# Attention scores from 32-row groups of TensorE's array, two units at a time

**Profile.** One profiled execution on the slowest core, in us unless ns is written; L12 is line 12 of the kernel. 1 busy time (PEld: TensorE's weight loads), 2 busy tenths in 40 slices (PEclk: granted clock), 3 DMA queues, 4 the chain that ended last, 5 costly groups with the idle time before them and its releaser, 6 DMA issues. The chain is left out here.

```text
span 1314.5 us, 22608 instructions
## 1 busy us (share of the span) xinstructions
PE 1053.0 (80%) x7224; PEld 642.3 (49%) x7224; DVE 802.4 (61%) x2358; ACT 561.2 (43%) x1728; POOL 352.9 (27%) x498
## 2 busy tenths in 40 slices
PE   4585959575546679999999999999999999995690
PEld 3473738372112345555555565555555555553360
DVE  5776777673223646577667667767666766775222
ACT  3323233321001145565566566557556655672110
POOL 0000000003133334532551452254245132200204
PEclk9696868677566789999999999999899999997696
DMA  7510002007995211110110110011011011100344
GB/s 247 161 53 0 20 0 100 0 20 218 263 248 142 87 29 33 40 33 11 43 42 6 36 42 23 19 42 42 0 42 42 10 32 42 32 10 5 92 148 148
DMA packets 38096, 85.53 MB, mean 65 GB/s; under 512 B 7682, under 2 KB 19748, under 8 KB 34596
## 3 DMA queue, kind: packets, MB, share of 16 engines
q1 hardware_dynamic: 30884, 70.84, 19.4%
q0 software_dynamic: 3200, 9.43, 2.4%
q10 hardware_dynamic: 3968, 4.72, 1.0%
HBM read 56.14 MB, written 12.06 MB: 52 GB/s over the span
## 5 line engine op out<-in xcount | busy, mean ns | idle before, releaser
L1027 ACT ACTIVATE pc<-bank,nm 128x128 f32<-128x128 f32 x1024 | 292.6, 375 | 200.3 <-DVE nm L1232 198.5
L1409 PE MATMUL bank<-kd,qT 128*128 128x512 f32 x512 | 284.9, 639 | 4.2 <-DMA kd<-kb 4.2
L1232 DVE TENSOR_REDUCE nm<-bank 128x4 f32<-128x512 f32 x256 | 176.5, 689 | 142.0 <-PE bank L1409 139.3
L1379 PEld LDWEIGHTS bank<-idn,pc 128*128 128x128 f32 x1024 | 124.7, 142 | 168.4 <-issue 109.2
L1379 PE MATMUL bank<-idn,pc 128*128 128x128 f32 x1024 | 157.0, 276 | 20.8 <-DVE pcT L1213 18.3
L125 POOL TENSOR_SCALAR onehot<-iota_t,idx1f 128x128 bf16<-128x128 f32 x256 | 149.4, 600 | 8.7 <-POOLq L957 4.5
L1227 DVE TENSOR_TENSOR bank<-bank,mk 128x512 f32<-128x512 f32 x128 | 89.3, 697 | 86.8 <-PE bank L1409 83.5
L898 POOL TENSOR_TENSOR rot<-qk,sinv 128x256 f32<-128x256 f32 x16 | 9.8, 612 | 374.7 <-ACT qk L986 374.7
L1391 PE MATMUL bank<-pcT,vv 128*32 128x128 f32 x2048 | 109.7, 286 | 0.4 <-DVE pcT L1213 0.4
L1409 PEld LDWEIGHTS bank<-kd,qT 128*128 128x128 f32 x512 | 77.5, 191 | 43.7 <-issue 38.6
L1290 PE MATMUL bank<-shared,onehot 128*128 128x256 bf16 x768 | 94.9, 279 | 3.5 <-PEq L605 2.7
(11 more groups left out here) (233 smaller groups left out, 1602.0 us busy)
## 6 DMA issues: line engine op xcount, KB each, us to landing
wgu<-in_w_gu SPq DMA_DIRECT2D x16, 1408.0 KB, 28.9
kd<-kb SPq DMA_DIRECT2D x128, 128.0 KB, 2.4
wd<-in_w_d SPq DMA_DIRECT2D x16, 704.0 KB
rows<-row SPq DMA_DIRECT2D x16, 160.0 KB, 1.8
rows<-zrow SPq DMA_DIRECT2D x20, 128.0 KB
X<-in_x SPq DMA_DIRECT2D x4, 512.0 KB, 5.4
shared<-in_ctx SPq DMA_DIRECT2D x4, 512.0 KB, 6.3
cT<-in_ctxT SPq DMA_DIRECT2D x16, 128.0 KB, 2.0
```

Source lines behind the costliest of these rows:

```text
L1027: last = sc.activation(pr[u % 4][:, h, :], score[u % 4][:, h * P:(h + 1) * P], ACT.Exp, bias=nm[:, u % 4, h:h + 1])
L1232: v.tensor_reduce(nm[:, u % 4, :], sp4, axis=AX.X, op=ALU.max, negate=True).then_inc(s["nm_ready"], 1)
L1379: last = t.transpose(trp[:, h * P:(h + 1) * P], pr[w % 4][:, h, :], idn[:, :])
L1409: t.matmul(score[u % 4][:, :], qT[p][:, c, :], kd[p][a][:, c, 4 * i:4 * i + 4, :], start=True, stop=True).then_inc(s["sc_ready"], 1)
```

**Old kernel.**

| | before |
|---|---|
| time, median of 3 runs | 1330.62 us (1316.96 to 1334.48) |
| span of the profiled execution | 1314.5 us |
| TensorE matmul busy | 1053.0 us (80%) |
| VectorE busy | 802.4 us (61%) |
| ScalarE busy | 561.2 us (43%) |
| GpSimd busy | 352.9 us (27%) |
| score matmuls (512 records) | 284.9 us busy |
| spreading of the keys | 128 transfers of 128 KB, 2.4 us from issue to landing |

**Task.**

```python
def _L1_xattn_ref(hidden_states, attention_mask, adapter, Wq, Wk, Wv, Wo, gate):
    ...
    q = q * cos + _rotate_half(q) * sin
    k = k * cos + _rotate_half(k) * sin
    scores = jnp.einsum('bhqd,bhkd->bhqk', q, k) * inv_sqrt_d
    scores = scores + attention_mask
    scores = jnp.maximum(scores, jnp.finfo(scores.dtype).min)
    w = jax.nn.softmax(scores.astype(jnp.float32), axis=-1).astype(q.dtype)
    attn_output = jnp.einsum('bhqk,bhkd->bhqd', w, v)
    ...
    a_scores = jnp.einsum('bhqd,bhkd->bhqk', q, a_k) * inv_sqrt_d
    a_scores = jnp.tanh(gate) * jax.nn.softmax(a_scores.astype(jnp.float32), axis=-1).astype(q.dtype)
    attn_output = attn_output + jnp.einsum('bhqk,bhkd->bhqd', a_scores, a_v)
    attn_output = attn_output.transpose(0, 2, 1, 3).reshape(bsz, q_len, hid)
    return attn_output @ Wo
```

**Change tried.** The scores of a unit are one matmul over the 32 partitions that hold its four heads, with `kb` itself as the moving operand; units u and u+1 (u even) use neighbouring 32-row groups and are issued one behind the other after one wait. `kd`, its clears and its transfers are gone; `kb` is double-buffered by batch parity, and GpSimd waits for the scores of the batch element before the last one rather than for transfers.

```diff
-            kb = [sb(f"kb{a}", [P, HC, 4, P], where=ph) for a in range(2)]
-            kd = [[sb(f"kd{p}{a}", [P, HC, 16, P], where=ph) for a in range(2)] for p in range(2)]
+            kb = [[sb(f"kb{p}{a}", [P, HC, 4, P], where=ph) for a in range(2)] for p in range(2)]
...
-                    def spread_keys(b, p):
-
-                        for a in (1, 0):
-                            sp.wait_ge(s["kb_ready"], b * 2 + 2 - a)
-                            for g in range(4):
-                                sp.dma_start(kd[p][a][32 * g:32 * g + 32, :, 4 * g:4 * g + 4, :], kb[a][32 * g:32 * g + 32, :, :, :]).then_inc(kd_in[p], 16)
...
-                    def keys(b, a, spread):
+                    def keys(b, p, a, scored):
...
-                            for p, n in spread:
-                                pool.wait_ge(kd_in[p], n)
+                            if scored is not None:
+                                pool.wait_ge(s["sc_ready"], scored)
                         for c in range(HC):
-                            gp.tensor_tensor(kb[a][:, c, :, :], kT[:, a, c, :].unsqueeze(1).to_broadcast([P, 4, P]),
+                            gp.tensor_tensor(kb[p][a][:, c, :, :], kT[:, a, c, :].unsqueeze(1).to_broadcast([P, 4, P]),
...
-                    for a in (1, 0):
-                        v.memset(kd[0][a][:, :, :, :], 0.0).then_inc(s["kd_zero"], 1)
...
-                    for a in (1, 0):
-                        v.memset(kd[1][a][:, :, :, :], 0.0).then_inc(s["kd_zero"], 1)
...
-                    def turn(b, p, loads, spread, has1, has2, end1, end2, first=False):
-                        pe.wait_ge(kd_in[p], spread)
+                    def scores(b, p, u):
+                        a, c, g = u // NM, u % NM // 4, u % 4
+                        rows = slice(32 * g, 32 * g + 32)
+                        t.matmul(score[g][:, :], qT[p][rows, c, :], kb[p][a][rows, c, :, :],
+                                 start=True, stop=True).then_inc(s["sc_ready"], 1)
+
+                    def turn(b, p, loads, has1, has2, end1, end2, first=False):
+                        pe.wait_ge(s["kb_ready"], b * 2 + 2)
                         for u in range(U):
 
-                            if u >= 4 or not first:
-                                pe.wait_ge(s["p_ready"], b * U + u - 3)
-                            a, c, i = u // NM, u % NM // 4, u % 4
-                            t.matmul(score[u % 4][:, :], qT[p][:, c, :], kd[p][a][:, c, 4 * i:4 * i + 4, :],
-                                     start=True, stop=True).then_inc(s["sc_ready"], 1)
+                            if u % 2 == 0:
+                                if u >= 4 or not first:
+                                    pe.wait_ge(s["p_ready"], b * U + u - 2)
+                                scores(b, p, u)
+                                scores(b, p, u + 1)
                             if u >= 3:
                                 transposes(b, u - 3, first)
```

More of the change, by code:

```diff
@@ L813, in build @@
             names = ["comb_ready", "comb_taken", "xc_ready", "xcT_ready", "xcT_sb", "qk_ready", "qk_sb", "ka_ready",
-                     "ka_sb", "v_ready", "v_sb", "rope_ready", "qkT_ready", "qkT_sb", "kb_ready", "kd_zero", "at_ready", "aT_ready", "aT_sb",
+                     "ka_sb", "v_ready", "v_sb", "rope_ready", "qkT_ready", "qkT_sb", "kb_ready", "at_ready", "aT_ready", "aT_sb",
                      "wo_ready", "wo_taken", "x4_ready", "x4T_ready", "x4T_sb", "lg_ready", "ln_ready", "e8_ready", "m_ready",
@@ L825, in build @@
             xn4_out = [sem(f"xn4_out{p}") for p in range(2)]
-            kd_in = [sem(f"kd_in{p}") for p in range(2)]
             score = pb[0:4]
@@ L866, in _ @@
                         sp.dma_start(w2s[q][:, :, :], w2[:, q, :, :]).then_inc(w2_in[q], 16)
-                    sp.wait_ge(s["kd_zero"], 2)
-                    spread_keys(0, 0)
-                    sp.wait_ge(s["kd_zero"], 4)
                     with sp.Fori(1, B // 2) as it:
                         load(it * 2, 0)
-                        spread_keys(it * 2 - 1, 1)
                         load(it * 2 + 1, 1)
-                        spread_keys(it * 2, 0)
-                    spread_keys(B - 1, 1)
                 @block.gpsimd
@@ L927, in scatter, with turn @@
                                                 bounds_check=SLOTS2 - 1, oob_is_err=False).then_inc(xn4_out[p], 16)
-                    def turn(b, p, has1, has2, end2, scattered, spread):
+                    def turn(b, p, has1, has2, end2, scattered, scored):
                         if has2:
@@ L938, in turn @@
                         if has1:
-                            keys(b + 1, 1, [(p, spread)])
-                            keys(b + 1, 0, [])
+                            keys(b + 1, 1 - p, 1, scored)
+                            keys(b + 1, 1 - p, 0, None)
                         if end2:
@@ L946, in _ @@
                     rope(0)
-                    keys(0, 1, [])
-                    keys(0, 0, [])
+                    keys(0, 0, 1, None)
+                    keys(0, 0, 0, None)
                     for b, has1, has2, end1, end2 in FIRST:
-                        turn(b, b % 2, has1, has2, end2, 0, 128)
+                        turn(b, b % 2, has1, has2, end2, 0, b * U if b else None)
                     pool.wait_ge(pool_done, did.n)
@@ L953, in _ @@
                     with pool.Fori(*LOOP) as b:
-                        turn(b, 0, True, True, True, b * 8, b * 64 + 128)
-                        turn(b + 1, 1, True, True, True, b * 8, b * 64 + 128)
+                        turn(b, 0, True, True, True, b * 8, b * U)
+                        turn(b + 1, 1, True, True, True, b * 8, b * U + U)
                         pool.wait_ge(pool_done, did.n)
@@ L958, in _ @@
                     for b, has1, has2, end1, end2 in LASTS + ENDS:
-                        turn(b, b % 2, has1, has2, end2, 16 * (b // 2), 128 * (b // 2 + 1))
+                        turn(b, b % 2, has1, has2, end2, 16 * (b // 2), b * U)
                     pool.wait_ge(pool_done, did.n)
@@ L1433, in _ @@
                     for b, has1, has2, end1, end2 in FIRST:
-                        turn(b, b % 2, 32 * ((b + 1) // 2 + 1), 128, has1, has2, end1, end2, b == 0)
+                        turn(b, b % 2, 32 * ((b + 1) // 2 + 1), has1, has2, end1, end2, b == 0)
                     with pe.Fori(*LOOP) as b:
-                        turn(b, 0, b * 16 + 32, b * 64 + 128, True, True, True, True)
-                        turn(b + 1, 1, b * 16 + 64, b * 64 + 128, True, True, True, True)
+                        turn(b, 0, b * 16 + 32, True, True, True, True)
+                        turn(b + 1, 1, b * 16 + 64, True, True, True, True)
                     for b, has1, has2, end1, end2 in LASTS:
-                        turn(b, b % 2, 32 * ((b + 1) // 2 + 1), 128 * (b // 2 + 1), has1, has2, end1, end2)
+                        turn(b, b % 2, 32 * ((b + 1) // 2 + 1), has1, has2, end1, end2)
                     for w in (13, 14, 15):
```

**Outcome.** Faster: a run takes 1.5% less time than it did.

| | before | after |
|---|---|---|
| time, median of 4 runs | 1328.02 us | 1298.03 us (1291.47 to 1300.37) |
| ratio | | 0.9849, 95% interval 0.9807 to 0.9892 |
| span of the profiled execution | 1314.5 us | 1297.3 us |
| mean granted TensorE clock over the span | 0.875 | 0.812 |
| TensorE matmul busy | 1053.0 us | 1035.5 us |

The kernel is 1.5% faster, 30 us by the medians; 108 us were forecast, and the time lies above the forecast's range of 1188 to 1268 us. The score matmuls lost 118 us of busy time, but TensorE as a whole lost only 17.5 us.

The account below looks back on a forecast made before the run. The prediction took TensorE to bound the attention stage. From 1330 us it took 108, made of 95 to 100 us in the stage and about 10 at its start, giving about 1222 us, range 1188 to 1268.

Parts of the forecast that it names:

- neighbouring row groups work side by side: Score products in the attention stage: a pair of units costs about 1.0 us in place of 1.94, 0.47 us less per unit.
- only one of a pair's four passes would be hidden: Score pairs: two passes of one unit hold the second unit back; about half the gain, about 1265 us.
- the row groups would run one after another: Score pairs: no gain from row groups, and the earlier wait for the exponential eats the start's 10 us; 1328 us.
- the clears and the wait for the spread keys: Start of the attention stage: two clears of 3.47 us and a TensorE wait of 4.22 us go, about 10 us.
- new waits: Chain of scores, maximum, exponential and transposes: waits take back some of at most 120 us, leaving 95 to 100 us.
- the freed time in the stage: Attention stage, 256 units: at most 120 us saved by pairing, counted as 95 to 100 us after waits.
- the forecast's own stretch of 150 us: Attention stage: the 150 us in which TensorE is busy 144 us, VectorE 103 and ScalarE 90.
- The spreading of the keys: Attention stage: TensorE waits 4.22 us for spread keys at the start; later the spreading is off the path.

**Why the prediction was right or wrong.**

**The main cause of the small gain.** The change freed TensorE as forecast, and the clock took most of it back. After the change TensorE stood at half clock for 174 us of the attention stage (from 485 us on), against 6.8 us before. In the middle of the stage a microsecond at half clock cost 0.41 us (a batch element took 47.94 us with 17.1 us of it and 42.39 us with 3.4); the last two batch elements, with 44 of the 174 us, lost about 12 us (89.8 us, where with twenty added products, at full clock, they took 78.2). Together this is 65 to 70 us. The profiled 1297.3 us less this is about 1230 us, an estimate, and the forecast was 1222. What shows the cause is that adding ten full-row products of no use per batch element, where TensorE waits for VectorE, brought the changed kernel from 0.985 to 0.952 of the time before, at full clock in most batch elements, while the same products made the old kernel slower, 1.017.

**Right: neighbouring row groups work side by side.** A unit is the scores of four heads, two passes of 512 columns; the change issues two units as a pair on neighbouring 32-row groups. The forecast put a pair at about 1.0 us; it took 1.06 us, and one 32-row unit issued singly took 1.05 us. The second unit of a pair costs next to nothing. The Trainium skill, page "TensorE: Matmul & The Clock Gate", section "Measured speedup vs the span model", has this too, with a measured speedup of 3.07 for four row tiles; here two gave 1.05 x 2 / 1.06 = 1.98, so the trace agrees for two, and no run here tried four. The forecast's rivals, in which only one of a pair's four passes would be hidden or the row groups would run one after another, are out. One part was credited to the wrong cause: two full-row units issued in a row held TensorE 1.71 us in place of 2 x 0.97, so about a quarter of the pair's saving needs no row groups.

**Partly right: the start.** About 10 us were forecast for the clears and the wait for the spread keys. The first score matmul came 7.3 us earlier, but 3.3 us of that lie ahead of the stage; from the first product of the stage to the first score matmul it took 32.9 us before and 28.8 us after, so about 4 us were saved.

**Slightly off: the waits.** The forecast expected the stage to be up to 120 us shorter and left 95 to 100 us of it after new waits, 6.1 us per batch element. At full clock a batch element would go from 46.3 to about 41.0 us, 5.3 us, or 85 us in 16, an estimate. The forecast rested on VectorE being busy 2.0 of 2.4 us per unit, and that was an average: at the head of a batch element VectorE is busy 3.5 of 4 us and TensorE waits, and elsewhere TensorE is full and VectorE waits.

**Wrong: the step that failed.** The forecast priced the freed time in the stage at 95 to 100 us. It took every duration from rows at a granted clock of 0.98 to 1.00 and assumed, without saying so, that the clock stays there when score matmuls fill 32 of 128 rows and TensorE has less to do. What the runs showed in its place is a clock at half for 174 us, which took 65 to 70 us back. None of the forecast's rivals was about the clock; they were about the array, and the pair's 1.06 us puts them out. The old trace carried the warning. In its own stretches with TensorE less busy, the clock was 0.82 (390 to 550 us, busy 125 of 160 us) and 0.67 (1190 to 1220 us, busy 11 of 30 us):

```profile
390.00:550.00 160.00, 125.39 (x819) 66.64 (x812) 81.45 (x173) 60.29 (x185) 72.42 (x111) 0.82 0.27 75
1190.00:1220.00 30.00, 11.19 (x82) 6.79 (x74) 15.38 (x81) 4.52 (x15) 1.14 (x2) 0.67 0.01 5
```

And the 0.98 in the forecast's own stretch of 150 us was one fall to half clock, 6.8 us from 934.1 us, at the head of a batch element. TensorE's busy share (80% before and after) hides all this, because passes at half clock take twice as long (a pair of units held TensorE 1.06 us at full clock and 2.01 us at half).

**What brings the clock down.** Two things, shown apart in part. One is idle time: at the head of a batch element TensorE waits 2.0 to 2.2 us for VectorE, and the falls of the changed kernel come there. With this time filled the clock held in most batch elements, even when the filling used only 32 rows. The other is the 32-row products. Issued singly they leave TensorE busy over 97% of the time, with waits of 6.3 us in 300 us against 15.2 in the kernel before, and yet the clock was low for 287 us and the kernel took 1474 us. With the head of the batch element filled by 32-row products the clock still fell there, at 901.7 us, behind 7 us without a wait. And the pairing alone, with full rows, waits as much as the changed kernel (13.5 against 12.7 us in 300 us, the longest wait 1.2 against 1.5 us) and kept full clock over these 300 us, where the changed kernel fell to half in each batch element. The Trainium skill, page "TensorE: Matmul & The Clock Gate", section "What's actually happening", says that the clock is set by how busy the engine has been of late. The fall after the wait at 728 to 732 us agrees with the Trainium skill; the clock of the 32-row products issued singly, which stayed at half through 23 us without a gap, does not follow from busy time alone, and there the measurement goes further than the Trainium skill. How much of the change's own loss belongs to the idle time and how much to the 32-row products stays open.

**Not the causes.** The later wait and the paired issue: with full-row products they made the old kernel 1% faster (0.9897). From the first to the last score matmul that kernel took 710 us, the changed one 713 and the kernel before 725, so in the profiled executions the row groups, once the clock fell, added nothing to what the pairing gains alone. The spreading of the keys: score matmuls waited for it 4.2 us in all, at the start.

**What to carry to other kernels.**

A sum for TensorE work that is taken out, or put on fewer rows of the array, must ask at which clock the rest will run: look in the trace for stretches of the same kernel with a like load, and at the granted clock beside them, before pricing the gain at full clock. After such a change, read the granted clock in steps of a few microseconds, since busy shares do not show it. Where another engine then sets the pace for a few units, the gain is kept only if those units are made shorter for that engine, or TensorE is kept at work there; ten products of no use per batch element were worth 3% here, and cost 1.7% in the kernel whose clock was full. Before crediting a packed form with a gain, time the new order of issue with the old form: here the order alone gave most of what the whole change gave (0.990 and 0.985 of the time before).

**What was not expected of the hardware.**

Products over 32 rows, issued one unit at a time, took as long as full-row ones to within 0.08 us per unit (1.05 against 0.97) and still let the clock fall in every batch element, 20.5 to 23.9 us each, with less waiting than before. Where products over 32 rows were put in the place of a wait, the clock once fell (at 901.7 us) with no wait in the 7 us ahead. Work without use made the kernel faster: 0.952 with ten products per batch element, 0.964 with twenty, which kept the clock full from 485 us to the stage's end but were no longer all hidden. And pairing full-row score products, with no other change, gained 1%: two units in a row held TensorE 1.71 us in place of 2 x 0.97.
